# Last seven output products of the first layer's slots put behind the loop, next layer's gate weights loaded later

## The diff under test

For slots 32 to 38 the output product leaves the iteration. The seven products follow behind the loop, each with a hidden tile and down weights of its own, put where the second layer's weights will come (so wg can't be loaded yet). ScalarE copies two of them out, takes the logarithm of the step size, and copies out the other five. VectorE no longer waits for an output product in the last iterations. SyncE stores the first batch's B and C rows after slot 31, not 33. The load of wg goes from the loop's iteration 0 to the third scan batch, in four parts.

```diff
+LATE = ROUTED - 7
+        late_hs = [wg[:, k * HID:(k + 1) * HID] for k in range(ROUTED - LATE)]
+        late_d = [wd[:, 4 * S + k * HID:4 * S + (k + 1) * HID] for k in range(5)] + [wg[:, 7 * HID:8 * HID], wu[:, 8 * HID:9 * HID]]
-        LOAD_AT = {0: (wg, "wg")}
# SyncE
-                        if i == 33:
+                        if i == LATE - 1:
                             store_rows(0)
# TensorE, in the iteration
+                        if h >= LATE + 2:
+                            pe.wait_ge(*hs_set[0].at(h - 1))
...
-                    if valid(y):
+                    if valid(y) and y < LATE:
# TensorE, behind it (its waits for ld_f1 go from 144 to 192)
+            def late_down(y):
+                pe.wait_ge(*down_in[0].at(y + 1))
+                pe.wait_ge(*hs_set[0].at(y + 1))
+                pe.wait_ge(*yout_set[0].at(y - 1))
+                for j in range(HB):
+                    last = mm_(bank(y_bank[0][y % 2], D), late_hs[y - LATE][:, j * P:(j + 1) * P], late_d[y - LATE][:, j * D:(j + 1) * D],
+                               start=(j == 0), stop=(j == HB - 1))
+                last.then_inc(y_ps[0].sem, 1)
+
             moe(0)
+            for y in range(LATE, ROUTED):
+                late_down(y)
             shared_down(0, 2)
             shared_down(0, 3)
# ScalarE
+                def take_slot(y):
+                    q = y % RING
+                    act.wait_ge(*y_ps[0].at(y + 1))
+                    if y >= RING:
+                        act.wait_ge(slot_sent[q], y // RING * 16)
+                    cp(yout[q][:, :], bank(y_bank[0][y % 2], D)).then_inc(yout_set[0].sem, 1)
...
-                        A(hs[p], bank(4 + p), ACT.Silu).then_inc(hs_set[0].sem, 1)
+                        A(late_hs[h - LATE] if h >= LATE else hs[p], bank(4 + p), ACT.Silu).then_inc(hs_set[0].sem, 1)
                     if i == ROUTED - 2:
                         act.preload_act_table_set(LN_EXP)
                         soft_exp()
...
+                    if valid(y) and y < LATE:
+                        take_slot(y)
...
                 slot_steps(step_fixed if l else step)
+                if l == 0:
+                    for y in range(LATE, LATE + 2):
+                        take_slot(y)
+                    soft_log(0)
+                    for y in range(LATE + 2, ROUTED):
+                        take_slot(y)
...
-                    if b < 2 and j in DOWN_LOADS:
+                    if b < 3 and j in DOWN_LOADS:
...
-                        w, name = ((wd, "wd"), (wu, "wu"))[b]
+                        w, name = ((wd, "wd"), (wu, "wu"), (wg, "wg"))[b]
...
             moe(0)
-            soft_log(0)
# VectorE
-                    V.tensor_copy(own_d[i % 2], (wd if l else w2)[:, ds(e, HID)]).then_inc(down_in[l].sem, 1)
+                    V.tensor_copy(late_d[i - LATE] if l == 0 and i >= LATE else own_d[i % 2],
+                                  (wd if l else w2)[:, ds(e, HID)]).then_inc(down_in[l].sem, 1)
...
-                        dve.wait_ge(*y_ps[l].at(h - 1))
+                        if l:
+                            dve.wait_ge(*y_ps[1].at(h - 1))
```

More of the change, by code:

```diff
@@ L678, in moe @@
                 hbank = (4, 6)
-                pe.wait_ge(*((ld_f0, 32), (ld_f1, 144))[l])
+                pe.wait_ge(*((ld_f0, 32), (ld_f1, 192))[l])
                 if l == 0:
@@ L993, in shared_early @@
                     if g == 0:
-                        pe.wait_ge(ld_f1, 144)
+                        pe.wait_ge(ld_f1, 192)
                         pe.wait_ge(*nT_set[1].at(NB - 2))
```

## What the kernel has to compute

```python
# first layer's mixture: 8 experts, the 2 best of each row, and a shared one
shared = silu(x @ shared_w1.T) @ shared_w2.T
h = einsum('td,ehd->teh', x, experts_w1)            # inner product, 128 -> 512
expert_out = einsum('teh,edh->ted', silu(h), experts_w2)   # output product, 512 -> 128
x = layernorm(x + shared + einsum('ted,te->td', expert_out, gates))
# second layer, state space part
xz = rmsnorm(x, norm_w) @ W_in;  x_in, z = split(xz)
x_act = silu(causal_conv(x_in, conv_w));  x_db = x_act @ W_x
delta = softplus(x_db[..., :64] @ W_dt + b_dt)      # step size
h = exp(delta * A) * h + (delta * x_act) * B        # per step, 16 states
y = sum(h * C) + x_act * D;  x = layernorm(2 * x + (y * silu(z)) @ W_out)
# second layer's mixture
h = silu(x @ w_gate[e]) * (x @ w_up[e]);  out += w_full[:, e] * (h @ w_down[e])
```

## Where the time went without the edit

| | |
|---|---|
| median of the runs | 611.68 us |
| the profiled execution | 606.84 us |
| its span in the profile | 605.0 us |
| TensorE, VectorE busy | 84%, 75% of the span |
| GpSimd, ScalarE busy | 62%, 56% |
| the first layer's slot loop | from about 102 to 190 us |
| four scan batches | from about 197 us, some 55 us each |
| load of wg | 2304 KB, 10.6 us from issue to landing |
| one part of wd, of wu | 576 KB, 5.8 and 4.4 us |

### Its profile

How to read it: one execution, slowest core, us unless ns; L and a number is a source line. 1 busy time by engine, 2 the same in 40 slices (tenths; PEclk the granted TensorE clock), 3 DMA queues, 4 the chain that set the end, 5 groups by cost and what they waited for, 6 DMA issues and landing times.

```text
span 605.0 us, 9686 instructions
## 1 busy us (share of the span) xinstructions
PE 508.1 (84%) x3244; PEld 401.5 (66%) x3244; DVE 455.1 (75%) x987; ACT 337.8 (56%) x622; POOL 374.9 (62%) x306
## 2 busy tenths in 40 slices
PE   8988988999999695479548956899787899999985
PEld 5665565899879454366436645454356799999965
DVE  3454486557537999999989999999868666565684
ACT  4444463344545779566956597689151445455443
POOL 1011105747775879987898699789640777677630
PEclk9999998999999798599867985999998999999997
DMA  4152301623232866375535544543100111122412
GB/s 125 53 193 90 120 0 47 220 70 89 67 72 85 262 197 220 112 241 179 191 114 182 145 146 140 174 141 126 33 20 0 49 48 47 44 53 49 127 39 72
DMA packets 43329, 66.30 MB, mean 110 GB/s; under 512 B 7522, under 2 KB 21415, under 8 KB 42897
## 3 DMA queue, kind: packets, MB, share of 16 engines
q1 hardware_dynamic: 36352, 44.31, 23.5%
q10 hardware_dynamic: 2160, 12.06, 6.0%
q0 software_dynamic: 4768, 9.32, 5.9%
HBM read 57.60 MB, written 8.52 MB: 109 GB/s over the span
## 4 chain that ended last, share of the span: by engine, by line
PE 43%; DVE 22%; issue 15%; POOL 10%; DMA 4%; ACT 4%; SPq 0%; POOLq 0%; ACTq 0%; DVEq 0%
PE ps L748 6%; PE ps L752 6%; PE ps L760 5%; PE ps L776 5%; PE ps L784 5%; DVE wide L1999 4%; DVE ps L1992 4%; POOL w L2141 3%; DMA w<-bc_rows 3%; DVE w L1999 2%; PE ps L842 2%; POOL wide L2141 2%; DVE work L1672 1%; DMA rows<-xn_rows,source 1%; POOL work L2103 1%
## 5 line engine op out<-in xcount | busy, mean ns | idle before, releaser
L2227 POOL DMA_INDIRECT rows<-xn_rows,source x78 | 77.4, 992 | 70.8 <-DVE place L1681 25.3
L1999 DVE TENSOR_TENSOR_SCAN wide<-work,ps 128x512 f32<-128x512 f32 x86 | 99.7, 1201 | 2.1 <-POOL wide L2141 1.0
L1992 DVE TENSOR_TENSOR ps<-ps,w 128x512 f32<-128x512 f32 x128 | 81.4, 681 | 1.1 <-ACT ps L1089 1.0
L1374 ACT ACTIVATE work<-work,a_neg 128x512 f32<-128x512 f32 x86 | 56.8, 712 | 15.1 <-DVE wide L1999 9.4
L1731 DVE TENSOR_TENSOR wide<-wide,ps 128x512 f32<-128x512 f32 x39 | 26.8, 688 | 41.7 <-PE ps L752 40.7
L940 PE MATMUL ps<-ident,w 128*128 128x128 f32 x192 | 33.9, 335 | 27.2 <-POOL w L2141 27.2
L2141 POOL TENSOR_TENSOR wide<-wide,w 128x1024 f32<-128x1024 f32 x22 | 51.9, 2363 | 5.5 <-DVE wide L1999 5.5
L2141 POOL TENSOR_TENSOR w<-wide,w 128x1024 f32<-128x1024 f32 (+1 forms) x21 | 48.9, 2331 | 10.2 <-DVE wide L1999 9.9
L940 PEld LDWEIGHTS ps<-ident,w 128*128 128x128 f32 x192 | 28.1, 173 | 37.4 <-POOL w L2141 32.5
L1999 DVE TENSOR_TENSOR_SCAN w<-rows,ps 128x512 f32<-128x512 f32 x42 | 48.7, 1201 | 0.0
L940 PE MATMUL ps<-ident,wide 128*128 128x128 f32 x192 | 31.0, 316 | 16.2 <-POOL wide L2141 16.1
(11 more groups left out here) (347 smaller groups left out, 1292.4 us busy)
## 6 DMA issues: line engine op xcount, KB each, us to landing
w<-bc_rows SPq DMA_DIRECT2D x128, 256.0 KB, 3.5
w<-in_w ACTq DMA_DIRECT2D x2, 2304.0 KB, 9.0
wg<-in_wg ACTq DMA_DIRECT2D x1, 2304.0 KB, 10.6
wd<-in_wd ACTq DMA_DIRECT2D x4, 576.0 KB, 5.8
wu<-in_wu ACTq DMA_DIRECT2D x4, 576.0 KB, 4.4
w<-y_choice SPq DMA_DIRECT2D x8, 256.0 KB, 4.0
y_slots<-yout SPq DMA_DIRECT2D x20, 64.0 KB, 1.8
rows<-xn_rows,source POOLq DMA_INDIRECT x78, 2.7
```

The lines of the kernel that those rows point to most:

```text
L1374: last = A(dA[n % 3][:, h, lo:S], delta[n // NS % 2][:, h, lo:S], ACT.Exp, scale=a_neg[:, j + h * NS:j + h * NS + 1])
L1992: V.tensor_tensor(dbu[:, h, :], du[:, h, :], bc_all[j % 4][:, 0:S], ALU.mult).then_inc(dbu_set, 1)
L1999: V.tensor_tensor_scan(st[n % 3][:, h, :], dA[n % 3][:, h, :], dbu[:, h, :], 0.0, ALU.mult, ALU.add).then_inc(st_set if h else st_half, 1)
L2227: G.indirect_dma_start(out=xin[i % RING][:, :], out_offset=None, in_=xn_rows, in_offset=bass.IndirectOffsetOnAxis(ap=source[:, i:i + 1], a ...
```

## Expected

The prediction took the last slot's copy, which du and the first row load wait for, to set the scan's start. 611.7 before, 1.5 for the later scan and 0.5 for wg's load gave 613.7; stated 613.5 us, range 609.5 to 616.5.

## Measured

Slower: a run takes 0.65% more time than it did.

| | before | after |
|---|---|---|
| median of 9 runs | 610.7 us | 614.94 us |
| lowest to highest | 607.13 to 613.7 us | 612.41 to 616.68 us |
| ratio | | 1.0065, 95% interval 1.0043 to 1.0088 |
| the profiled execution | 606.84 us | 616.68 us |

What follows compares the result with a forecast made beforehand.

Steps and rivals of the forecast that it cites:

- load of wg: Third scan batch: four issues of 0.33 us on ScalarE and 2.3 MB beside the row loads add 0.5 us; the loop gains nothing.
- the scan's first product: Start of the scan: the row load lands near 199.0 us, so the scan starts 1.5 us later.
- the last copy: ScalarE behind the slot loop: slots 36 to 38 wait behind the logarithm; last copy ends near 194.8 us, 2.8 us later.
- the output products aren't saved: First layer's slot loop: TensorE does the seven products, 6.2 us in all, right after the loop instead.
- an earlier step size doesn't start the scan: Before the scan: exponential ends 2.7 us earlier, near 189.0 us, but du and first row load wait for the last slot's copy.
- The rival that the forecast named: Behind the loop: late products drain without waiting, last copy ends at 191, du alone starts the scan 2 us earlier: 609.7 us.
- GpSimd's gathers: GpSimd before the scan: eight gathers shift from 194.72 to 197.5 us, which its slack in the first batch takes.

## Review

### Why the time rose as forecast, and twice as far

**The main cause.** The change made the kernel slower by 0.65% (614.94 against 610.7 us; in a second set of runs 612.91 us, 0.42%) because the scan's first row load (B spread over the partitions, the other operand of the scan's first product) is issued by SyncE behind the stores of all slots, and the last slots' copies came late: they stand in ScalarE's order behind the logarithm of the step size, and the logarithm waited 3.19 us for VectorE, itself held in the norm of the second sequence by GpSimd's powers behind eight gathers. Measured from TensorE's turn (transpose) of slot 34, a point in the loop that all the kernels have, the last copy ended 5.9 us later than before and the scan's first product 4.5 us later. Three runs show it, each undoing one link only: with the logarithm behind all the copies the kernel took 611.73 us and the first product came 4.0 us earlier; with the logarithm's input ahead of the norm 610.93 us and 3.3 us earlier; with the first row loads issued ahead of the late stores 610.21 us and 4.3 us earlier. Against the kernel before these are 1.0014 (0.9987 to 1.0040), 1.0020 (0.9994 to 1.0046) and 1.0017 (0.9981 to 1.0053). The intervals reach into that of the second set (1.0006 to 1.0079), so it is the traces, more than the times, that show the cause.

**Right: the output products aren't saved, and an earlier step size doesn't start the scan.** The forecast was that TensorE does the seven products anyway, that the last inner product moves up by 2.4 us and the exponential ends 2.7 us earlier, and that this is lost since the row load and du (the step size times the scan's input) both wait for the last slot's copy. From slot 34's turn the last inner product began 3.3 us earlier (10.42 against 13.68 us behind it) and the exponential ended 3.5 us earlier, and the chain that ended last ran through the last copy, its store and the row load. The Trainium skill, "DMA: Bandwidth & Descriptors", section "Anatomy of one DMA — SWDGE (gpsimd) path", says that DMA engines don't wait on semaphores and any such wait is held by the issuing sequencer before dispatch. The traces agree for this load on SyncE's queue: it went out 0.45 us behind the last copy's end (201.10 to 201.55 us), and 7.0 us ahead of it (187.37 against 194.37 us) once it stood ahead of the late stores. The rival that the forecast named, late products that drain without waiting and a scan that starts 2 us earlier, didn't come: even with the logarithm behind all the copies the last copy ended 1.5 us later than before and the scan began 0.5 us later.

**Wrong in size: the last copy, +2.8 us forecast, +5.9 and +4.3 us in two traces of the changed kernel.** This is the step that was most off. The forecast saw the copies of slots 34 to 38 behind the logarithm, but its 2.8 us leave little room for a wait of the logarithm longer than the one before, when it started 0.8 us behind the exponential's end (192.43 and 191.67 us). In the kernel before, GpSimd's powers ended at 189.5 us, 2.2 us ahead of the exponential, so the norm in between was free. With the exponential 3.5 us earlier and GpSimd's gathers where they were, the powers ended 1.5 us behind it (192.81 against 191.35 us), and the norm of 1.3 us and its input came on top. The logarithm started 3.5 us behind the exponential's end. An engine that gains overtakes a partner that had slack only at the old speed.

**Wrong in size: the scan's first product, +1.5 us forecast, +4.5 and +4.0 us in the same two traces.** The relation was right: du and the row load had 1.2 us between them before (196.22 and 197.44 us), which the later copy used up first. From 4.3 us for the copy it gives 3.1 us, and a run with TensorE kept busy in the wait measured 2.9 us. The rest, 1.1 us in one trace, was one slow issue of a store ahead of the load (1.44 us instead of 0.32); the other trace had the three last products at a granted clock of 0.66 instead, 1.6 us more. The clock isn't bound to the change: a second execution of the same kernel had 1.00 there, and with TensorE kept busy the time was 612.4 us against 612.91 us, a difference that the intervals don't resolve. GpSimd's gathers, forecast 2.8 us later, came 5.6 us later, and its slack took that too: the first batch lasted 57.06 us in both kernels.

**Wrong by little: the load of wg.** The forecast gave it +0.5 us in the third batch and nothing back in the loop. With the load's move alone the kernel took 611.17 us, ratio 1.0011 (0.9978 to 1.0044), the third batch 57.82 us against 57.83, and the loop gave back 0.55 us: 70.40 against 70.95 us from its first output product to slot 34's turn. A share of 70.73 of 71 us looked like nothing to win. But in the loop's first 9.38 us, with the load under way, TensorE did 71 matmuls and waited 0.23 us for a gather; without the load it did 75.

**The sum.** 611.7 + 1.5 + 0.5 us make 613.7 us, and 613.5 us was stated. Measured were 614.94 us, inside 609.5 to 616.5, but above a before of 610.7 us. The move forecast was some 2 us, the one measured 4 us, and by the ratio of the second set (1.0042) 2.6 us. That the time came out so near owes something to luck: the two medians of before differ by 1 us in the direction that helps, and a range of 7 us also held a gain of 2 us.

**The table load** took 1.28 us in every trace, at 188.99 us in the kernel after, and the exponential started at 190.29 us, 0.02 us behind its end. The Trainium skill, "ScalarE: Activation LUTs", section "What ACT_TABLE_LOAD costs", gives about 1283 ns for the load and about 1380 ns of drain on top. The first number agrees; the second isn't seen here, where the Silu ahead ended at 188.98 us and the exponential behind followed at once, and the measurement decides: the switch cost 1.3 us.

### What to carry to other kernels

When work is moved so that one input comes earlier, look up the engine's whole order from there to the goal: each queue is served in order, so a wait that was free (GpSimd's powers, 2.2 us ahead of the exponential) becomes the one that ends last, and whatever is queued behind it pays too, here five copies that TensorE waits for before it may write the next products. Work put behind a loop isn't deferred for free when a load in another queue is issued only after its last store; issue such a load ahead of the stores (the scan began 4.3 us earlier here). And compare two traces from a mark behind the code that differs by chance, not by their spans: these lay 9.8 us apart for a change of 4 us.

### What the runs showed that was not expected

- The granted clock of TensorE at the same place of the same program differs between executions: 0.66 and 1.00 in the stretch of the last three late products, after the same idle stretches of 1.5 and 2.6 us. It can also take back what an earlier stage won. In a second trace of the changed kernel the scan started 2.0 us earlier than in the first (203.11 and 205.13 us), and the fourth batch started at the same time (382.66 and 382.69 us). The second trace, windows in the third batch:

```profile
330.64:334.64 4.00, 3.32 (x10) 1.88 (x9) 4.00 (x5) 2.13 (x4) 2.81 (x3) 0.50 0.77 216
```

  and the first, the same part of the batch:

```profile
332.66:336.66 4.00, 2.44 (x10) 1.54 (x11) 4.00 (x5) 1.75 (x4) 2.81 (x3) 1.00 0.91 229
```

  At 0.50, the lower of the two levels (1.2 of 2.4 GHz), TensorE entered the stretch in which it has no gap, and its convolution for the next batch came later against VectorE's scan: the chain of that trace runs through it, VectorE waited for ScalarE 1.25 and 0.87 us near the batch's end where it had waited 0.59 us once, and the batch lasted 59.83 us, not 57.84. The run with the logarithm's input ahead of the norm had 0.50 at the same place of the third batch, too, and a batch of 59.60 us: of its 3.3 us at the scan's start 1.6 us were left at the fourth batch's. With the logarithm behind all copies the batch lasted 57.84 us and all 4.0 us were left.
- Behind the scan the same is seen. In the 6 us that begin some 16 us behind VectorE's last scan product, first before, then after:

```profile
445.20:451.20 6.00, 5.76 (x29) 3.88 (x30) 3.41 (x18) 2.60 (x7) 1.32 (x1) 1.00 0.17 48
```

```profile
453.20:459.20 6.00, 5.72 (x13) 3.55 (x14) 2.75 (x15) 0.64 (x3) 0.00 (x0) 0.50 0.16 48
```

  At a granted clock of 0.50 TensorE did 13 matmuls, at 1.00 it did 29, in a part that the change leaves as it was.
- The issue of a store of 64 KB on SyncE takes 0.32 us, but the last of three in a row took 1.31 to 1.44 us in three of the six executions of the kernel after and its variants, and 0.32 us in the other three; what decides it stays open.
